# Attention with fp32 probabilities as the moving operand: two heads in the two column halves of TensorE

## The edit

The two heads of a pair now alternate from tile to tile. The turned probabilities are copied out once, in fp32, by ScalarE alone. They become the moving operand, 256 queries at a time (a group of four tiles); the fp32 values of one head, 64 columns wide, are stationary. Head 0 writes the partitions 0 to 63 of the result and head 1 the partitions 64 to 127, so the result comes out turned. The reciprocals of the row sums are brought into the same layout by four matmuls with the identity. VectorE's low part, its scaling into `o_nat` and the eight transposes of `o_nat` go. Probabilities and masks have two buffers instead of three and four, and both k stacks are loaded at the end of the step.

```diff
-        v_nat = sb("v_nat", [P, NK, 2, 2, HD], fp16)
-        mask_sb = sb("mask_sb", [P, 4, L], fp32)
+        v_nat = sb("v_nat", [P, NK, 2, HD], fp32)
+        mask_sb = sb("mask_sb", [P, NMASK, L], fp32)
...
-        prob = sb("prob", [P, 3, L], fp32)
-        pt_hi = sb("pt_hi", [P, 2, L], fp16)
-        pt_lo = sb("pt_lo", [P, 2, L], fp16)
-        o_nat = sb("o_nat", [P, NK, P], fp32)
+        prob = sb("prob", [P, NPROB, L], fp32)
+        p_turned = sb("p_turned", [P, 2, 2, NK, GQ], fp32)
+        inv_sb = sb("inv_sb", [P, GQ], fp32)
...
-                    if i == 13 and not last:
-                        stack_k(t + 1, 0)
...
                 sp.wait_ge(s_s, t * NQ + NQ)
-                if last:
-                    stack_k(t + 1, 0)
-                stack_k(t + 1, 1)
+                for h in range(2):
+                    stack_k(t + 1, h)
                 stack_q(t + 1)
...
-                def high(i):
-                    for h in range(2):
-                        act.wait_ge(s_t, t * 2 * NQ + (2 * i + h + 1) + FREE)
-                        if h == 0:
-                            act.wait_ge(s_pv, t * NQ + max(i - 1, 0) + FREE)
-                        nc.scalar.activation(pt_hi[:, i % 2, h * HALF:(h + 1) * HALF], pt[:, h, :], ACT.Copy,
-                                             scale=P_SCALE).then_inc(s_hi, 1)
+                def turned_out(i):
+                    act.wait_ge(s_t, t * NQ + (i + 1) + FREE)
+                    if i % NG == 0:
+                        act.wait_ge(s_pv, t * NG + max(i // NG - 1, 0) + FREE)
+                    nc.scalar.activation(p_turned[:, i // NG % 2, i % 2, :, i // 2 % 2 * P:(i // 2 % 2 + 1) * P],
+                                         pt[:].rearrange("p a (k q) -> p (a k) q", q=P), ACT.Copy).then_inc(s_ev, 1)
+
+                def inverse_out(g):
+                    act.wait_ge(s_pv, t * NG + (g + 1) + FREE)
+                    nc.scalar.activation(inv_sb[:], pv[:, 1, :], ACT.Copy).then_inc(s_inv, 1)
...
                 def scores(i):
-                    h, q = i // NK, i % NK
+                    h, q = i % 2, i // 2
...
-                def values(i):
-                    h, g = i // NK, i // 4
-                    if i % 4 == 0:
-                        pe.wait_ge(s_on, t * 4 + g + FREE)
-                    pe.wait_ge(s_lo, t * 2 * NQ + (2 * i + 2))
-                    for k in range(NK):
-                        for r in range(2):
-                            nc.tensor.matmul(pv[:, i % 4], pt_hi[:, i % 2, k * P:(k + 1) * P], v_nat[:, k, h, r, :],
-                                             start=(k == 0 and r == 0), stop=False)
-                    for k in range(NK):
-                        mm = nc.tensor.matmul(pv[:, i % 4], pt_lo[:, i % 2, k * P:(k + 1) * P],
-                                              v_nat[:, k, h, 0, :], start=False, stop=(k == NK - 1))
-                    mm.then_inc(s_pv, 1)
+                def values(g):
+                    pe.wait_ge(s_ev, t * NQ + NG * (g + 1) + FREE)
+                    pe.wait_ge(s_att, t * NG + g + FREE)
+                    for k in range(NK):
+                        for h in range(2):
+                            nc.tensor.matmul(pv[h * HD:(h + 1) * HD, 0, :], v_nat[:, k, h, :],
+                                             p_turned[:, g % 2, h, k, :], start=(k == 0), stop=(k == NK - 1))
+                    pe.wait_ge(s_rec, t * NG + (g + 1))
+                    for u in range(2):
+                        for h in range(2):
+                            at = NG * g + 2 * u + h
+                            mm = nc.tensor.matmul(pv[h * HD:(h + 1) * HD, 1, u * P:(u + 1) * P],
+                                                  rowrec[:, at:at + 1].to_broadcast([P, HD]), ident[:],
+                                                  start=True, stop=True)
+                    mm.then_inc(s_pv, 1)
...
-                def low(i):
-                    for h in range(2):
-                        dve.wait_ge(s_hi, t * 2 * NQ + (2 * i + h + 1))
-                        nc.vector.scalar_tensor_tensor(pt_lo[:, i % 2, h * HALF:(h + 1) * HALF], pt[:, h, :], P_SCALE,
-                                                       pt_hi[:, i % 2, h * HALF:(h + 1) * HALF],
-                                                       ALU.mult, ALU.subtract).then_inc(s_lo, 1)
...
+                def attended(g):
+                    dve.wait_ge(s_inv, t * NG + (g + 1))
+                    nc.vector.tensor_tensor(attended_of(j)[:, g * GQ:(g + 1) * GQ], pv[:, 0, :], inv_sb[:],
+                                            ALU.mult).then_inc(s_att, 1)
```

More of the change, by code:

```diff
@@ L36 @@
 LAG = 2
+NG = 4
+GQ = 2 * P
+NPROB = 2
+NMASK = 2
 LATE = 7
@@ L39 @@
 W_SCALE = 256.0
-P_SCALE = 4096.0
 GN_EPS = 1e-5
@@ L354, in main @@
         pt = pb("pt", [P, 2, HALF], fp32)
-        pv = pb("pv", [P, 4, HD], fp32)
+        pv = pb("pv", [P, 2, GQ], fp32)
         s_ready = sem("s_ready")
-        s_mask = [sem(f"s_mask{n}") for n in range(4)]
+        s_mask = [sem(f"s_mask{n}") for n in range(NMASK)]
         s_wkq = sem("s_wkq")
@@ L372, in main @@
         s_vt = sem("s_vt")
-        s_vhi = sem("s_vhi")
-        s_vlo = sem("s_vlo")
+        s_vev = sem("s_vev")
         s_vpad = sem("s_vpad")
@@ L380, in main @@
         s_t = sem("s_t")
-        s_hi = sem("s_hi")
-        s_lo = sem("s_lo")
+        s_ev = sem("s_ev")
         s_pv = sem("s_pv")
         s_rec = sem("s_rec")
-        s_on = sem("s_on")
+        s_inv = sem("s_inv")
+        s_att = sem("s_att")
         s_dw = sem("s_dw")
@@ L456, in step @@
                 for i in range(NQ):
-                    sp.wait_ge(s_min, t * NQ + max(i - 3, 0) + FREE)
-                    sp.dma_start(mask_sb[:, i % 4, :], mask[j * 2 + i // NK, i % NK]).then_inc(s_mask[i % 4], 16)
+                    sp.wait_ge(s_min, t * NQ + max(i - NMASK + 1, 0) + FREE)
+                    sp.dma_start(mask_sb[:, i % NMASK, :], mask[j * 2 + i % 2, i // 2]).then_inc(s_mask[i % NMASK], 16)
                     if first and i == 4:
@@ L574, in rotated_high, with value_out @@
                 nc.scalar.activation(kq_hi[:, n, :], kq[:, n, :], ACT.Copy).then_inc(s_rhi, 1)
-            def value_highs(p):
-                for h in range(2):
[L578 to L581, removed]
+            def value_out(p):
+                act.wait_ge(s_vt, p * 2 + 1)
+                act.wait_ge(s_pv, p * NG + FREE)
+                nc.scalar.activation(v_nat[:, 0:4], ps[:, 1, 0, :].rearrange("p (k h c) -> p k h c", k=4, h=2),
+                                     ACT.Copy).then_inc(s_vev, 1)
             def pad(n):
@@ L593, in _ @@
             rotated_high(0, 1)
-            value_highs(0)
+            value_out(0)
             act.wait_ge(s_pev, 6)
@@ L618, in output_high @@
                 def output_high(p, k):
-                    act.wait_ge(s_ota, p * 2 + 2 + FREE)
+                    act.wait_ge(s_ota, p + 1 + FREE)
                     nc.scalar.activation(o_split[:, k, 0, :], dw_all[:], ACT.Copy).then_inc(s_othi, 1)
@@ L632, in step @@
                     if LAG <= i < NQ + LAG:
-                        high(i - LAG)
+                        turned_out(i - LAG)
+                    if i >= LAG + 5 and (i - LAG - 5) % NG == 0:
+                        inverse_out((i - LAG - 5) // NG)
                     if i < NQ:
                         act.wait_ge(s_min, t * NQ + (i + 1) + FREE)
-                        act.wait_ge(s_t, t * 2 * NQ + max(2 * (i - 2), 0) + FREE)
-                        nc.scalar.activation(prob[:, i % 3, :], ps[:, i % 2].rearrange("p a n -> p (a n)"), ACT.Exp, scale=-1.0,
+                        act.wait_ge(s_t, t * NQ + max(i - NPROB + 1, 0) + FREE)
+                        nc.scalar.activation(prob[:, i % NPROB, :], ps[:, i % 2].rearrange("p a n -> p (a n)"), ACT.Exp, scale=-1.0,
                                              bias=neg_max[:, i:i + 1], accum_out=rowsum[:, i:i + 1]).then_inc(s_exp, 1)
@@ L659, in step @@
                     copy_out(t + 1, 5)
-                value_highs(t + 1)
+                value_out(t + 1)
                 if last:
@@ L663, in step @@
                 act.wait_ge(s_dw, t * DVE_TAPS + DVE_TAPS)
+                act.wait_ge(s_pev, t * 6 + 12)
                 pad(t)
@@ L719, in scores @@
                     if i == 1:
-                        pe.wait_ge(s_vlo, t * 2 + 2)
+                        pe.wait_ge(s_vev, t * 2 + 2)
                     if i >= 2:
@@ L730, in transposes @@
                     pe.wait_ge(s_exp, t * NQ + (i + 1) + FREE)
[L731 to L739, removed]
@@ L755, in turn_outputs @@
[L755 to L762, removed]
+                    pe.wait_ge(s_ev, t * NQ + i + FREE)
+                    for k in range(NK):
+                        mm = nc.tensor.transpose(pt[:, k // 4, k % 4 * P:(k % 4 + 1) * P],
+                                                 prob[:, i % NPROB, k * P:(k + 1) * P], ident[:])
@@ L767, in step @@
```

(64 more changed lines are left out.)

6 lines of the change are left out of this document (3 added, 3 removed).

## The program it belongs to

```python
def _L0_conv_ref(x, sin, cos, mask, wq, bq, wk, bk, wv, bv, lepe_w, lepe_b, wo, bo):
    q = x @ wq.T + bq
    k = (x @ wk.T + bk) * scaling
    v = x @ wv.T + bv
    lepe = jax.lax.conv_general_dilated(v, lepe_w, window_strides=(1, 1), padding=[(2, 2), (2, 2)],
                                        dimension_numbers=('NHWC', 'HWIO', 'NHWC'), feature_group_count=C) + lepe_b
    ...
    qr = theta_shift(qh, sin, cos).reshape(B, NH, H * W, -1)
    kr = theta_shift(kh, sin, cos).reshape(B, NH, H * W, -1)
    vr = v.reshape(B, H, W, NH, -1).transpose(0, 3, 1, 2, 4).reshape(B, NH, H * W, -1)
    qk = jnp.einsum('bnld,bnmd->bnlm', qr, kr) + mask
    attn = jax.nn.softmax(qk, axis=-1)
    out = jnp.einsum('bnlm,bnmd->bnld', attn, vr)
    out = jnp.swapaxes(out, 1, 2).reshape(B, H, W, -1) + lepe
    return out @ wo.T + bo
...
x = x + _L0_conv_ref(_gn(x), ...)
```

## Baseline

| | before |
|---|---|
| time, median of 3 runs | 4147.1 us (4145.66 to 4151.65) |
| time of the profiled execution | 4146.67 us |
| its span, and mean granted clock share | 4145.0 us, 0.983 |
| TensorE busy (matmul) | 3726.3 us, 90% |
| VectorE busy | 3507.1 us, 85% |
| ScalarE busy | 2989.2 us, 72% |
| GpSimd busy | 2242.2 us, 54% |
| chain that ended last | PE 33%, DVE 30%, issue 27%, ACT 6% |

### Profiler output for the unedited kernel

One profiled execution on the slowest core, in us unless ns is written; L12 is line 12 of the kernel. 1 busy time (PEld: TensorE's weight loads), 2 busy tenths in 40 slices (PEclk: granted clock), 3 DMA queues, 4 the chain that ended last, 5 costly groups with the idle time before them and its releaser, 6 DMA issues.

```text
span 4145.0 us, 103908 instructions
## 1 busy us (share of the span) xinstructions
PE 3726.3 (90%) x35768; PEld 2352.3 (57%) x35768; DVE 3507.1 (85%) x4933; ACT 2989.2 (72%) x4572; POOL 2242.2 (54%) x972
## 2 busy tenths in 40 slices
PE   3999899998899989999899998999989998999988
PEld 1566546665466654566556665566655666456654
DVE  4899959999599995999859998699977999689994
ACT  3788747887487874888758886588856888478873
POOL 2565535655365653656525665456544665446553
PEclk9999999999999999999999999999999999999999
DMA  7555545555455445555455454555535555355553
GB/s 270 197 173 187 180 146 171 174 187 177 148 180 179 165 169 169 163 189 175 161 165 193 168 181 149 171 183 181 203 116 189 175 173 212 113 191 182 182 185 105
DMA packets 223064, 722.68 MB, mean 174 GB/s; under 512 B 31168, under 2 KB 31424, under 8 KB 218560
## 3 DMA queue, kind: packets, MB, share of 16 engines
q1 hardware_dynamic: 213952, 684.41, 49.5%
q0 software_dynamic: 8832, 34.61, 2.1%
HBM read 555.84 MB, written 34.60 MB: 142 GB/s over the span
## 4 chain that ended last, share of the span: by engine, by line
PE 33%; DVE 30%; issue 27%; ACT 6%; DVEq 2%; DMA 1%; ACTq 0%; POOL 0%; SPq 0%; POOLq 0%
PE pj L690 10%; PE ps L816 9%; DVE pt_lo L890 7%; DVE dw L882 7%; PE pt L738 6%; DVE ps L929 6%; PE pv L748 3%; PE ps L725 3%; ACT pt_hi L604 2%; DVE kq L842 2%; DVE kq L837 2%; PE pv L751 1%; DVE kq_lo L846 1%; DVE neg_max L929 1%; ACT prob L637 1%
## 5 line engine op out<-in xcount | busy, mean ns | idle before, releaser
L536 POOL TENSOR_TENSOR dw_all<-dw_all,tap 128x1024 f32<-128x1024 f32 x576 | 1456.9, 2529 | 816.6 <-ACT tap L614 812.0
L690 PE MATMUL pj<-xraw,w_sb 128*128 128x512 f16 x5292 | 1307.9, 385 | 109.6 <-ACT kq L568 52.5
L637 ACT ACTIVATE prob<-ps,neg_max 128x1024 f32<-128x1024 f32 x768 | 860.4, 1120 | 376.1 <-DVE neg_max L929 367.9
L890 DVE SCALAR_TENSOR_TENSOR pt_lo<-pt,pt_hi 128x512 f16<-128x512 f32 x1536 | 986.2, 682 | 155.8 <-ACT pt_hi L604 155.0
L738 PE MATMUL pt<-ident,prob 128*128 128x128 f32 x6144 | 875.1, 282 | 179.8 <-DVE pt_lo L890 177.9
L929 DVE CUSTOM_DVE_ANT_0 ps<-ps,mask_sb 128x1024 f32<-128x1024 f32 x768 | 940.9, 1226 | 13.5 <-PE ps L725 6.8
L738 PEld LDWEIGHTS pt<-ident,prob 128*128 128x128 f32 x6144 | 699.0, 143 | 440.9 <-DVE pt_lo L890 341.9
L604 ACT ACTIVATE pt_hi<-pt 128x512 f16<-128x512 f32 x1536 | 838.4, 598 | 108.5 <-PE pt L738 101.7
L690 PEld LDWEIGHTS pj<-xraw,w_sb 128*128 128x128 f16 x5292 | 505.8, 99 | 607.0 <-ACT kq L568 72.0
L614 ACT ACTIVATE tap<-v_pad,dw_cols 128x1024 f32<-128x1024 f32 x672 | 786.3, 1172 | 0.0
L882 DVE SCALAR_TENSOR_TENSOR dw<-v_pad,dw_cols,dw 128x1024 f32<-128x1024 f32 x480 | 634.2, 1321 | 1.7
(11 more groups left out here) (72 smaller groups left out, 3127.3 us busy)
## 6 DMA issues: line engine op xcount, KB each, us to landing
mask_sb<-mask_in SPq DMA_DIRECT2D x768, 512.0 KB, 3.8
kq_swap<-kq SPq DMA_DIRECT2D x196, 256.0 KB, 2.5
w_sb<-w_scr SPq DMA_DIRECT2D x50, 768.0 KB, 6.3
xraw<-xt_in SPq DMA_DIRECT2D x18, 1536.0 KB, 11.7
k_hihi<-kq_hi SPq DMA_DIRECT2D x196, 128.0 KB, 2.3
k_lolo<-kq_lo SPq DMA_DIRECT2D x196, 128.0 KB, 2.4
x_res<-xt_in SPq DMA_DIRECT2D x96, 256.0 KB, 2.9
out_t<-out_sb POOLq DMA_DIRECT2D x96, 256.0 KB, 3.0
```

What stands on the lines that cost most here:

```text
L536: nc.gpsimd.tensor_tensor(dw_all[:], tap[:, 0] if k == 1 else dw_all[:], dw[:] if k == DW_AT else tap[:, n % 2], ALU.add).then_inc(s_add, 1)
L637: nc.scalar.activation(prob[:, i % 3, :], ps[:, i % 2].rearrange("p a n -> p (a n)"), ACT.Exp, scale=-1.0, bias=neg_max[:, i:i + 1], accum ...
L690: mm = nc.tensor.matmul(pj[:], w_sb[:, n, k, s, :], xn[:, k, m, h * HALF:(h + 1) * HALF], start=(y == 0), stop=(y == PER - 1))
L890: nc.vector.scalar_tensor_tensor(pt_lo[:, i % 2, h * HALF:(h + 1) * HALF], pt[:, h, :], P_SCALE, pt_hi[:, i % 2, h * HALF:(h + 1) * HALF], ...
```

## Measured

Slower: a run takes 7.5% more time than it did.

The changed kernel takes 4458.5 us in the median of 4 runs (4454.57 to 4464.34), the kernel before 4147.9 us in the median of 4 (4145.66 to 4151.65): ratio 1.0749, 95% interval 1.073 to 1.0768. It is 311 us slower.

What follows compares the result with a forecast made beforehand. Bound by TensorE in mid-step: +195 us of value products, -45 us of `o_nat` turns and about 200 to 250 us of idle given back, not all of it returning, sum near 4060 us; range 3880 to 4500 us.

Steps and rivals of the forecast that it cites:

- the size of the work: TensorE's value products: 3.8 us a group, 1.0 us more in each of 192 groups, +195 us, less 45 us for `o_nat` turns.
- other way to a slower kernel: Value products: the two column halves do not overlap, a group costs 7.7 us, +940 us, about 4750 us; slower overall 0.38.
- about 200 to 250 us of the 420 idle given back: TensorE's idle, mostly at ends and starts of steps and around VectorE's copies: 200 to 250 of 420 us would go.
- the mask buffers: Before the big loads: two mask buffers leave less lead, so not all idle comes back; no size given.
- The lump: A group's value products come as one piece of nearly 4 us, in which ScalarE runs dry; no separate size given.

## Looking back

### Why the prediction was wrong

The prediction was 4060 us, faster; the kernel takes 4458.5 us against 4147.9 us.

**The main cause.** TensorE has 180.5 us more work, nearly all of which reaches the end, and its idle time, which was forecast to fall, grew by 137.2 us. A transfer held back by the two mask buffers is 79 us of the slowdown. Added work and added idle make up the 318 us between the spans of the two profiled executions. This table has both for the kernels that bear on it:

| kernel | time, us | TensorE busy, us | idle, us |
|---|---|---|---|
| before | 4147.9 | 3726.3 | 418.7 |
| changed | 4458.5 | 3906.8 | 555.9 |
| changed, three of eight key blocks of the value product left out | 4368.9 | 3708.0 | 659.2 |
| changed, swap transfers issued earlier | 4379.4 | 3908.0 | 473.0 |
| swap transfers earlier, and three of eight key blocks left out | 4150.2 | 3654.2 | 495.3 |
| swap transfers earlier, and half of GpSimd's additions left out | 4219.7 | 3862.4 | 356.7 |
| swap transfers earlier, and the value product spread over three turns | 4286.1 | 3926.5 | 367.2 |

The swap transfer is the one that exchanges the channels of the next pair's queries or keys for their rotation. A step, one pair of heads, has 16 turns, one for each score tile.

Two parts are shown. The late swap is 79 us: two mask buffers hold back the transfers issued behind them, and with these issued earlier the idle time fell by 83 us at the same busy time. The added work is the larger part: with the swaps early, 254 us less of busy time gave 229 us less of time, nine tenths. At this rate the 180.5 us added are worth about 160 us, an estimate. The 50 to 70 us that are left are idle time of the new order that stays when the swap is early (473.0 against 418.7 us). The kernel that equals the one before, 4150.2 us, does less work than it and waits longer. It shows that work reaches the end, and not that work and swap are the whole slowdown.

**Right: the size of the work.** The prediction had each fp32 product at 0.43 us, the two halves side by side, 3.8 us a group and +195 us, less 45 us for the turns of `o_nat`: +150 us. The trace has 4.05 us from start to start against 2.80 us before, +240 us over 192 groups, less 42 us; TensorE's busy time rose by 180.5 us. With the heads put one after the other instead of alternating, a group took 6.68 us and the kernel 4958.8 us, so the halves really overlap. The prediction's other way to a slower kernel, halves that do not overlap, was thus not what happened. (Its price of about 4750 us is less than its own terms give: 4147 + 940 - 45 - 250 is about 4790 us.)

**Wrong: "about 200 to 250 us of the 420 idle given back".** This step failed. TensorE's idle rose from 418.7 to 555.9 us: a term of -200 to -250 us came out as +137 us, which is nearly all of the miss. What the change removes are TensorE's waits for VectorE's low part and for its scaling into `o_nat`, 178 and 51 us. The step took it that these would go and that no other would grow. But the transposes' 178 us of waiting for VectorE's low part became 183 us of waiting for ScalarE's copy: the releaser changed, the wait stayed. And the projection's wait for ScalarE's copy of keys and queries, which the prediction does not mention, went from 52.5 to 199.7 us and is TensorE's largest in the changed kernel. Part of the 420 us was never to be given back by a faster VectorE: a single wait for the first weights was 40.5 us before and 40.4 us after.

What makes ScalarE's copies late is shown in part. The late swap is one cause, at the end of a step. VectorE's operations stretched by GpSimd are another, in turn 10: with early swaps and half of GpSimd's additions left out the transposes' wait was 52.6 us instead of 156.4 us. The projection's wait hardly moved with either, from 199.7 to 180.5 and 172.0 us; only the spread of the value product brought it down, to 75.6 us. One rival was not tried: the turned probabilities are now copied out in one piece of 1,024 columns, and TensorE waits for the whole of it, where it went on after each half before. The smaller number of probability buffers does not show: ScalarE's exponential waited 372.3 of its 373.5 us for VectorE's minimum.

**Under-weighed: the mask buffers.** The prediction said that two buffers leave less lead, and priced it at nothing. What waits in the changed kernel is mostly not the mask (20.2 us) but the swap issued behind it on the same program: VectorE's wait for it went from 25 to 256 us, and to 19 us once the swaps were issued earlier. No run had four mask buffers again.

**Not seen: VectorE's relief was partly eaten.** The low parts were 986 us, but VectorE's busy time fell by 566 us only. The tap operation of VectorE went from 1321 to 1965 ns in the mean, +309 us over 480 of them, with the same shape. With early swaps and half of GpSimd's additions left out it fell from 1935 to 1623 ns, and the time by 160 us, to 4219.7 us. That the two engines stretch each other is shown; how much of the 160 us is the stretching, and how much other effects of a shorter GpSimd, is not, and the kernel before was not run with that edit. The low part had one input in PSUM and one in SBUF; the tap and the rotation have both in SBUF. In the trace of before, two low parts within one of GpSimd's additions took 1.28 us together, 0.64 us each, no more than their mean of 682 ns. That they had kept VectorE out of GpSimd's way is a reading of the timelines and was not tried alone.

The Trainium skill, SBUF — State Buffer, section "SBUF: two separate sides", says that a port pair shared by VectorE and GpSimd is an exclusive lock: of a VectorE operation with two SBUF inputs and a GpSimd operation that reads SBUF, the one that starts first has it for its whole length, and the other is blocked. The trace of the changed kernel agrees. A tap operation alone takes 1.28 us; one that starts 0.05 us behind a GpSimd addition of 2.36 us takes 3.38 us and ends 1.07 us after it:

```profile
1781.37 1.28 DVE L865 SCALAR_TENSOR_TENSOR dw<-v_pad,dw_cols,dw 128x1024 f32<-128x1024 f32 x1
...
1784.40 2.36 POOL L533 TENSOR_TENSOR dw_all<-dw_all,tap 128x1024 f32<-128x1024 f32 x1 [4.03 <-ACT tap L613]
1784.45 3.38 DVE L865 SCALAR_TENSOR_TENSOR dw<-v_pad,dw_cols,dw 128x1024 f32<-128x1024 f32 x1
```

**The lump.** The prediction's remark that ScalarE runs dry in the lump of nearly 4 us holds: around a group in the trace of the changed kernel ScalarE stands for 3.19 us in front of the next turned copy. With early swaps and the value product spread over three turns the kernel took 4286.1 us, 93 us less than with early swaps alone, although the pieces cost TensorE's busy time 18 us. This is not the price of the lump alone, since the largest fall of idle time was in turn 10, where VectorE had met GpSimd. Spread with the swaps still late it took 4577.9 us, 119 us more, because the copy that frees the result's buffer stood behind the late swap.

**The causes hide one another.** Leaving out the three blocks alone gave 90 us, early swaps alone 79 us, both together 308 us. With the swap late, leaving out the blocks took 199 us of busy time and added 103 us of idle, at the end of a step (from 3.5 to about 4.8 us) and in turn 10 (from 0.1 to about 1.6 us). One of these runs alone would have pointed away from the work.

### What to carry to other kernels

Before idle time of the bounding engine is counted as a gain, name for each wait who will release it after the change, and for each wait on an engine that keeps its load, whether it can grow; a wait whose releaser only changes its name gives nothing back. When a buffer count is cut to make room, look at everything that is issued behind that buffer's loads in the same program, not only at the loads. And when two suspected costs sit on the same path, run both edits together: here each alone showed a good third of what it gave after the other.

### What the runs showed of the hardware

Two fp32 products with 64 stationary columns each, in different column halves, run side by side: 16 products of 256 columns take 3.51 us when they alternate (0.44 us a pair); with the heads in sequence a single product takes the same, 0.43 to 0.44 us, and the group with its reciprocals takes 6.68 us instead of 4.05 us.

The Trainium skill, FP8 and Floating Point Precision, TensorE Precision Notes, says that true fp32 takes four passes. The trace agrees: 0.44 us for 256 columns is four times the 0.11 us that half of a 512-column fp16 matmul takes (0.43 us for two of them).

Spreading the same products over more visits costs a little each time: three visits instead of one took 18 us more of busy time with early swaps, and 78 us more with late swaps, where a part may be the lower clock (a mean granted share of 0.961 against 0.974 in the changed kernel).

After TensorE had stood 2.46 us, soon after another pause of 2.22 us, its next eight transposes took 1.94 us instead of 1.04 us. The granted clock by stretch, in the changed kernel (span, busy times, then PEclk, DMA share and GB/s):

```profile
1805.20:1807.20 2.00, 1.94 (x9) 1.85 (x10) 2.00 (x4) 1.29 (x3) 0.12 (x1) 0.50 0.00 0
1809.60:1811.00 1.40, 1.40 (x9) 0.55 (x6) 0.00 (x0) 1.13 (x2) 1.40 (x1) 1.00 0.90 279
```

A share of 0.50 is 1.2 GHz and 1.00 is 2.4 GHz. The clock did not fall in the second pause: it was still 1.00 through the first, 2.22 us long, which ended at 1800.6 us; it fell at 1801.2 us, 0.6 us into the projection behind that pause, and was back at 1808.0 us. In between the two projections and the transposes took about 2.1 us more than at full clock. So a wait of the end of a step is paid in part a second time in the work right behind it.
